# A down projection whose weight tiles are fetched in two halves, and transposes that are collected in a list

### What does this kernel compute?

```python
def fp4_linear(x, w):
    return jnp.einsum('bsk,nk->bsn', fp4_quant_dequant(x), fp4_quant_dequant(w))
H, I = (1024, 2816)
gate = fp4_linear(x, w_gate)
y = fp4_linear(x, w_up)
h = silu(gate) * y
return fp4_linear(h, w_down)
...
x = x + 0.5 * _L1_ffn_ref(_layernorm(x), w_gate, w_up, w_down)
x = x + _L1_attn_ref(_layernorm(x), ...)
x = x + 0.5 * _L1_ffn_ref(_layernorm(x), w_gate, w_up, w_down)
```

### Which lines change?

The transposes of a chunk are put in a list, which is emptied at the top of the next chunk, and after the last chunk of a group. Each down-projection tile is fetched as two halves of 256 columns, the first by GpSimd's queue and the second by ScalarE's, each half with a `Buf` of its own; the matmul reads both.

```diff
-        s_wdr = [Buf() for _ in range(NWDR)]
+        s_wdr = [[Buf(), Buf()] for _ in range(NWDR)]
...
             emit_xtrans(st)
+            pend_T = []
             for ic in range(6):
                 w = GU_CH[ic]; i0 = GU_OFF[ic]
                 pw = ic % 2
+                for f in pend_T:
+                    f()
+                pend_T = []
                 b.dma_rw("sync", wg_ch[pw][:, :, 0:w], dgq[:, :, i0:i0 + w], writes=[s_wg[pw]])
...
                         pc = (tt * (w // 128) + j) % 2
-                        b.rw("tensor", lambda e, tt=tt, j=j, pc=pc: e.transpose(
-                            out=pt[pc][:], in_=hqs[:, tt, j * 128:(j + 1) * 128], identity=ident[:]),
-                            reads=[s_hqs, s_ident], writes=[s_pt[pc]])
-                        b.rw("scalar", lambda s, tt=tt, cc=cc0 + j, pc=pc: s.copy(
-                            out=hqT[:, tt, cc], in_=pt[pc][:]),
-                            reads=[s_pt[pc]], writes=[s_hqT])
+                        def emit_T(tt=tt, j=j, pc=pc, cc=cc0 + j):
+                            b.rw("tensor", lambda e, tt=tt, j=j, pc=pc: e.transpose(
+                                out=pt[pc][:], in_=hqs[:, tt, j * 128:(j + 1) * 128], identity=ident[:]),
+                                reads=[s_hqs, s_ident], writes=[s_pt[pc]])
+                            b.rw("scalar", lambda s, tt=tt, cc=cc, pc=pc: s.copy(
+                                out=hqT[:, tt, cc], in_=pt[pc][:]),
+                                reads=[s_pt[pc]], writes=[s_hqT])
+                        pend_T.append(emit_T)
+            for f in pend_T:
+                f()
             if st + 1 < 8:
                 emit_xquant(st + 1)
             for o in range(2):
                 def wd_dma(cc, o=o):
-                    b.dma_rw("gpsimd" if cc % 2 == 0 else "scalar",
-                             wdr[:, cc % NWDR],
-                             d_wdq[cc, :, o * 512:(o + 1) * 512],
-                             writes=[s_wdr[cc % NWDR]])
+                    b.dma_rw("gpsimd", wdr[:, cc % NWDR, 0:256],
+                             d_wdq[cc, :, o * 512:o * 512 + 256],
+                             writes=[s_wdr[cc % NWDR][0]])
+                    b.dma_rw("scalar", wdr[:, cc % NWDR, 256:512],
+                             d_wdq[cc, :, o * 512 + 256:o * 512 + 512],
+                             writes=[s_wdr[cc % NWDR][1]])
...
-                            reads=[s_hqT, s_wdr[sl]], writes=[s_pa[tt]])
+                            reads=[s_hqT, s_wdr[sl][0], s_wdr[sl][1]], writes=[s_pa[tt]])
```

### What did one profiled run look like?

The page is one execution under the profiler, slowest core; times in us unless marked ns, Lnnn a source line. Parts: engine busy times, 40 slices in busy tenths (PEclk is TensorE's granted clock), DMA queues, the critical chain, the costliest instruction groups (busy, mean ns, idle before and its releaser), DMA issues.

```text
span 12863.9 us, 98574 instructions; the slowest of 8 cores (12785.0 to 12863.9 us)
## 1 busy us (share of the span) xinstructions
PE 5244.9 (41%) x20624; PEld 2076.0 (16%) x20952; DVE 5515.7 (43%) x10372; ACT 2551.7 (20%) x7476; POOL 575.4 (4%) x963
## 2 busy tenths in 40 slices
PE   0424444443311013445454443754442554445552
PEld 0111111111100001112121221221111221121221
DVE  3444444435455546444444433332225444434441
ACT  0213333332211111111111110323331111111110
POOL 1000000000012220000000000000000000000001
PEclk9985555555555556766666676776666666667766
DMA  1010000000011101111111111000000111111112
GB/s 54 0 40 1 1 1 1 1 1 1 0 35 43 51 33 44 48 51 48 48 48 49 46 37 46 1 25 1 1 1 27 48 48 49 48 48 47 48 51 73
DMA packets 310651, 398.64 MB, mean 31 GB/s; under 512 B 26609, under 2 KB 268273, under 8 KB 309052
## 3 DMA queue, kind: packets, MB, share of 16 engines
q1 hardware_dynamic: 225596, 282.66, 6.9%
q0 software_dynamic: 33792, 63.50, 1.6%
q10 hardware_dynamic: 50688, 46.16, 1.1%
HBM read 358.13 MB, written 34.08 MB: 30 GB/s over the span
## 4 chain that ended last, share of the span: by engine, by line
PE 33%; DVE 27%; issue 14%; DMA 13%; ACT 10%; DVEq 1%; POOL 1%; ACTq 1%; POOLq 0%; SPq 0%; another core or an unknown queue 0%; PEldq 0%
DMA f_wdr_q<-wdq 6%; PE pa L934 6%; PE pa L939 5%; PE pa L976 5%; DVE f_v_q L862 2%; DVE f_mxs_q L851 2%; PE pa L557 2%; PE pt L957 2%; DVE f_qb_q L886 2%; DVE f_qb_q L877 2%; DVE f_hqs_q L891 2%; ACT f_hqT_q L960 1%; ACT l_out L1154 1%; PE pa L1047 1%; DMA wdq<-wq_tst 1%
## 5 line engine op out<-in xcount | busy, mean ns | idle before, releaser
L976 PE MATMUL pa<-f_wdr_q,f_hqT_q 128*128 128x512 bf16 x2752 | 949.8, 499 | 783.0 <-DMA f_wdr_q<-wdq 745.1
L957 PE MATMUL pt<-ident,f_hqs_q 128*128 128x128 bf16 x1408 | 355.4, 266 | 1987.4 <-DVE f_hqs_q L891 1779.9
L946 DVE TENSOR_TENSOR f_h_q<-f_h_q,pa 128x512 f32<-128x512 f32 (+1 forms) x384 | 247.1, 644 | 1971.8 <-PE pa L939 1839.7
L934 PE MATMUL pa<-f_wg_q,f_xqfm_q 128*128 128x512 bf16 (+1 forms) x2944 | 809.6, 423 | 31.0 <-ACT f_xqfm_q L918 18.2
L960 ACT COPY f_hqT_q<-pt 128x128 bf16<-128x128 bf16 x1408 | 375.8, 267 | 2098.0 <-PE pt L957 2033.4
L939 PE MATMUL pa<-f_wu_q,f_xqfm_q 128*128 128x512 bf16 (+1 forms) x3072 | 733.7, 386 | 0.0
L984 DVE SCALAR_TENSOR_TENSOR stream<-pa,stream 128x512 bf16<-128x512 f32 x128 | 79.5, 683 | 1115.2 <-PE pa L976 1115.2
L94 POOL DMA_DIRECT2D f_wdr_q<-wdq x352 | 201.2, 572 | 7688.9 <-PE pa L976 5467.3
L976 PEld LDWEIGHTS pa<-f_wdr_q,f_hqT_q 128*128 128x128 bf16 x2816 | 297.5, 116 | 1426.7 <-issue 1328.2
L957 PEld LDWEIGHTS pt<-ident,f_hqs_q 128*128 128x128 bf16 x1408 | 139.7, 104 | 2230.6 <-issue 2230.6
L943 ACT ACTIVATE f_h_q<-pa 128x512 f32<-128x512 f32 (+1 forms) x384 | 215.7, 562 | 1097.8 <-PE pa L934 993.0
(11 more groups left out here) (242 smaller groups left out, 10298.1 us busy)
## 6 DMA issues: line engine op xcount, KB each, us to landing
f_wg_q<-wgq SPq DMA_DIRECT2D x80, 1024.0 KB
f_wu_q<-wuq SPq DMA_DIRECT2D x80, 1024.0 KB
f_wdr_q<-wdq POOLq DMA_DIRECT2D x352, 128.0 KB, 2.5
f_wdr_q<-wdq ACTq DMA_DIRECT2D x352, 128.0 KB, 2.2
stage<-x SPq DMA_DIRECT2D x32, 512.0 KB
out<-stage SPq DMA_DIRECT2D x32, 512.0 KB
wq_st<-f_wg SPq DMA_DIRECT2D x22, 512.0 KB
wq_st<-f_wu SPq DMA_DIRECT2D x22, 512.0 KB
```

The costliest lines, as they stand in the source:

```text
L934: b.rw("tensor", lambda e, c=c, tt=tt, w=w, pw=pw, pg=pg: e.matmul(out=pa[pg][:, 0:w], lhsT=xq_fm[:, c, tt * 128:(tt + 1) * 128], rhs=wg_c ...
L957: b.rw("tensor", lambda e, tt=tt, j=j, pc=pc: e.transpose(out=pt[pc][:], in_=hqs[:, tt, j * 128:(j + 1) * 128], identity=ident[:]), reads= ...
L976: b.rw("tensor", lambda e, cc=cc, tt=tt, sl=sl: e.matmul(out=pa[tt][:], lhsT=hqT[:, tt, cc], rhs=wdr[:, sl], start=(cc == 0), stop=(cc == ...
```

### What were the times without the change?

| | |
|---|---|
| time, median of 2 runs | 12852.94 us (12829.82 to 12876.07) |
| profiled execution | 12865.44 us |
| its span on the slowest core (core 0) | 12863.9 us |
| granted TensorE clock, mean over core 0 | 0.658 of full speed |
| PE busy | 5244.9 us (41%) |
| VectorE (DVE) busy | 5515.7 us (43%) |
| ScalarE (ACT) busy | 2551.7 us (20%) |
| GpSimd (POOL) busy | 575.4 us (4%) |
| down-projection matmuls, busy and idle before them | 949.8 us and 783.0 us |
| chain that ended last: loads of down-projection tiles | 6% |

### What happened to the run time?

Change in run time: +0.55%.

The changed kernel takes 12947.3 us (median of 18 runs, 12914.02 to 13001.62), the kernel before 12876.07 us beside it (17 runs). The ratio is 1.0055, 95% interval [1.0038, 1.0073]: about 71 us slower, where 12845 us and a small gain were forecast.

What follows compares the result with a forecast made beforehand. The prediction took the second feed-forward layer's down projection to be bound by a round trip over two tile buffers. Shorter landings (34 us less) and the late first tile (27 us more) summed to 7 us less: 12845 us, range 12750 to 12960.

Steps and rivals of the forecast that it cites:

- the price of the first tile: Start of each token group's down projection: four matmuls of 0.43 us come after the wait, 1.7 us for 16 groups, 27 us more.
- The gain of the smaller transfers: Down-projection round trips: half a tile saves 0.2 us at most, taken as 0.1 us over about 340 trips, 34 us less.
- The list of transposes: Deferred transposes, emptied at the top of the next chunk before its matmuls: every engine gets the same order, 0 us.
- GpSimd's half ends the wait of a tile: Down-projection tiles: PE waits for the later half, and GpSimd's, landing in 2.5 us against ScalarE's 2.2 us, should still gate.
- doubled issues: GpSimd's issues while VectorE quantizes: if they stretched each trip by 1 us, 13190 us; chance 0.04 for slower by over 2%.
- within 2%: Whole kernel: time within 2% of the kernel before, given a chance of 0.93.

### Why was the prediction wrong?

**The main cause.** The changed kernel is slower because the first down-projection tile of each token group now needs ScalarE's queue. Its issue stands in program order behind four activations for the next group, and with them behind VectorE. TensorE starts the first tile 11.0 us after the last of its activations has been copied, where it started after 0.25 us, because GpSimd had fetched the tile ahead; and it is one tile behind for the rest of that column half. With that one tile fetched by GpSimd alone, and every other tile still in halves, the kernel took 12852.64 us, a ratio to the kernel before of 0.9994 [0.9975, 1.0013], where the whole change has 1.0055 [1.0038, 1.0073], and 1.0031 [1.0000, 1.0063] when measured again. Between these two kernels a down projection fell from 109.61 to 105.33 us; times 16 groups that is 68 us. Against the kernel before, whose down projections took 106.56 us, the loss in them is 49 us of the 71 us; the profiles don't place the rest firmly. The stages ahead took 32 us more (below), but the two calls together only 24.5 us more, and two profiles of equal instructions differ by 31 us in the two calls.

It is not the length of the wait that costs. In the last group of each call there is no next group, so no activations stand before the issue, and the first tile starts 2.0 us after the last copy, in the place of 12.3 us in the other fourteen. Yet there too the first column half ends 2.6 us later than before (50.8 against 48.2 us; 3.1 us in the others). What costs is that the first tile is no longer there ahead of time.

**The step that failed: the price of the first tile.** The prediction saw this wait and priced it at four matmuls at half clock, 1.7 us a group, 27 us in all. Measured from the last copy, the third tile starts 2.90 us later (13.07 to 15.97 us) and the first half ends 3.0 us later (57.31 to 60.33). The matmuls are not what is lost: when the wait ends, TensorE takes two tiles together in both kernels, but 20 more have to come through the two buffers where it was 19. Two tiles come in a round trip of 4.52 us, so one more takes half of it, 2.3 us, and 3.0 us were measured. With whole tiles and the two queues swapped the same wait appeared, and the half ended only 1.6 to 1.9 us later; but its trips were shorter too (4.37 us), which had brought the last pair of tiles 1.0 to 1.4 us forward, so that being one tile behind cost about 3 us there as well. The right term was 2.3 to 3.0 us for 16 groups, 37 to 48 us.

**The gain of the smaller transfers was taken as 0.1 us a trip, 34 us, and did not arrive.** The prediction had 0.2 us as its bound, half of the 0.40 us that the packets of a tile took; the landing fell by more, by 0.33 us. At full clock (all tiles of the trip at 2.4 GHz) a trip fell from 4.22 to 4.00 us; 0.1 us of the landing went to the second wait, since TensorE starts 0.24 us after the later half has landed and 0.14 us after a single transfer. But the granted clock over the trips was 0.75 in place of 0.79, and the mean trip stayed at 4.52 us. With the first tile fetched by GpSimd the trips were 4.41 us at a clock of 0.79, about the 0.1 us that was forecast, though the first half ended no sooner (57.22 against 57.31 us). Why the clock was lower in the changed kernel, in both of its profiles (0.75 and 0.72), is open. It is not that shorter trips lower it: with half of each tile left out the trips were 4.03 us, and the clock rose to 0.88.

The Trainium skill, "DMA: Bandwidth & Descriptors", section "Anatomy of one DMA — SWDGE (gpsimd) path", fits the time of a GpSimd-issued transfer as 2.0 us and the bytes over 436e3 per us. By that an estimate is 2.3 us for 128 KB and 2.15 us for 64 KB. The measured landings were 2.46 and 2.13 us: that most of a landing doesn't depend on the bytes agrees, the saving is 0.33 us where the fit gives 0.15 us, and the measurement decides.

**A cost that the prediction had no term for.** The profiled executions took 4839.2 us up to the first call of the changed block, against 4806.9 us, though not one instruction there differs. This stayed in the kernel with the repaired first tile (4834.8 us), so it is no part of the main cause. There the two calls themselves took 5909.1 us, against 5949.9 us before and 5918.6 us with the list alone, which offsets a part or all of it. The ratio of 0.9994 is that of the slowest core and hides a rest: in the timed runs the mean over the eight cores was 12826 us against 12814 us before, 12 us more (standard error 5), with the odd cores 41 us longer and the even ones, the slowest before, 17 us shorter. The changed kernel, measured again, had 58 us more in that mean (standard error 11). So the repair gives back most of the loss, and a small part stays; whether it is of the 32 us can't be told from these runs.

**What was right.** The list of transposes, emptied at the top of the next chunk, gives every engine the same order, and alone it measured 0.9996 [0.9974, 1.0018]. That GpSimd's half ends the wait of a tile in the steady trips fits the chain. Its doubled issues did not stretch: 560 ns on average, and 572 ns before. The whole stayed within 2%.

### What carries over to other kernels?

When a transfer is split over two queues, its first byte can start no sooner than the later queue reaches the issue: look at what else that engine does in program order, above all at the start of a stage, and leave tiles that are prefetched across a stage boundary to the queue that is idle. Price a tile that is no longer there ahead of time by the loop that has to bring it, and not by its matmuls: with two buffers, half a round trip or more. In a loop over two buffers that is bound by the round trip, landing time is what to buy: with half of each tile left out, and one wait and one issue per tile, it fell by 0.3 us and the ratio was 0.9858, a part of it through the higher clock.

### What did the runs show of the hardware that was not expected?

- The granted clock rose when the waits shrank: trips of 4.52 us ran at 0.79, trips of 4.03 us at 0.88, with the same matmuls.
- GpSimd starts an issue about 0.54 us after the end of the matmul that frees the buffer, ScalarE's queue 0.08 us after it (medians over the steady tiles, in the kernel before and in the changed one; the ends of matmuls are modelled in the profile).
- The four programs with 704 down-projection transfers took 4805.4 to 4808.8 us up to the first call, the four profiles of programs with 1408 took 4834.8 to 4843.4 us, with the same instructions in that stretch. It shows in the very first loads, of the input. The groups of instructions in the first 215 us of the changed kernel, core 3 (line engine op, count | busy us, mean ns | idle before):

```profile
L250 POOL CAST stream<-stage 128x1024 bf16<-128x1024 f32 x32 | 33.3, 1040 | 134.5 <-DMA stage<-x 134.5
```

GpSimd's 32 casts waited 134.5 us for the loads; in the kernel before, on the same core, 120.4 us. Why loads take longer in a program that has more transfers elsewhere is open; no run tried it.
